# A macaron block with a selective scan: softplus in one function, folds moved, product pairs added in one transfer

**Profiler page.** One profiled execution on the slowest core, in us unless ns is written; L12 is line 12 of the kernel. 1 busy time (PEld: TensorE's weight loads), 2 busy tenths in 40 slices (PEclk: granted clock), 3 DMA queues, 4 the chain that ended last, 5 costly groups with the idle time before them and its releaser, 6 DMA issues.

```text
span 835.1 us, 14030 instructions
## 1 busy us (share of the span) xinstructions
PE 656.1 (79%) x4946; PEld 538.0 (64%) x4946; DVE 678.4 (81%) x1089; ACT 555.2 (66%) x1165; POOL 662.1 (79%) x517
## 2 busy tenths in 40 slices
PE   4698595278879898888889889889889887147688
PEld 4486484166768676776678667767678766136567
DVE  4952799789978997898969996998789896899721
ACT  5662755866796768765895678676976597366141
POOL 0351498999899989989899989998999989699211
PEclk9898798779999999999999998999999999669889
DMA  9400269767865978396848795697839682897400
GB/s 362 134 1 8 95 153 204 175 136 158 187 153 125 204 170 185 65 214 134 188 104 185 152 192 138 137 192 167 189 83 216 146 183 71 186 197 147 89 1 26
DMA packets 42726, 122.12 MB, mean 146 GB/s; under 512 B 5920, under 2 KB 14880, under 8 KB 42656
## 3 DMA queue, kind: packets, MB, share of 16 engines
q0 software_dynamic: 19152, 69.74, 43.8%
q1 hardware_dynamic: 23504, 51.49, 20.5%
HBM read 47.03 MB, written 4.46 MB: 62 GB/s over the span
## 4 chain that ended last, share of the span: by engine, by line
POOL 32%; PE 22%; DVE 17%; ACT 12%; issue 12%; DMA 4%; DVEq 0%; POOLq 0%; ACTq 0%
PE work L428 15%; POOL shared L1215 13%; DVE states L988 10%; POOL hid_lo L1199 7%; POOL shared L1228 6%; PE stat L428 6%; DMA shared<-shared 4%; DVE shared L999 3%; ACT decay L787 2%; PE decay L428 1%; POOL shared L316 1%; DVE q L1033 1%; ACT q L805 1%; ACT tanh L725 1%; POOL sp_t L310 1%
## 5 line engine op out<-in xcount | busy, mean ns | idle before, releaser
L428 PE MATMUL work<-x_hi,q 128*128 128x256 f16 x1408 | 327.0, 281 | 41.0 <-DVE hid L954 22.7
L1215 POOL TENSOR_TENSOR shared<-shared,b_row 128x1024 f32<-128x1024 f32 x127 | 351.0, 2780 | 5.4 <-DVE states L988 4.6
L428 PE MATMUL work<-x_lo,q 128*128 128x256 f16 x1408 | 326.2, 281 | 0.0
L988 DVE TENSOR_TENSOR_SCAN states<-decay,last_state,shared 128x256 f32<-128x256 f32 x448 | 302.4, 737 | 8.4 <-ACT decay L787 2.4
L787 ACT ACTIVATE decay<-shared,a_neg 128x256 f32<-128x256 f32 x512 | 220.7, 468 | 85.4 <-DVE states L988 81.3
L1199 POOL TENSOR_TENSOR hid_lo<-hid,hid_hi 128x256 f16<-128x256 f32 x176 | 147.0, 1245 | 58.3 <-ACT hid_hi L733 58.1
L428 PEld LDWEIGHTS work<-x_hi,q 128*128 128x128 f16 x1408 | 142.7, 101 | 69.4 <-DVE hid L954 29.6
L428 PE MATMUL work<-hid_hi,q 128*128 128x256 f16 x693 | 165.2, 284 | 25.2 <-POOL hid_lo L1199 21.3
L1228 POOL DMA_DIRECT2D shared<-shared x126 | 152.9, 1218 | 20.2 <-DMA shared<-shared 19.3
L428 PE MATMUL work<-hid_lo,q 128*128 128x256 f16 x693 | 164.9, 284 | 0.0
L999 DVE TENSOR_TENSOR shared<-states,c_row 128x1024 f32<-128x1024 f32 x128 | 155.7, 1217 | 7.9 <-DVE states L988 0.5
(11 more groups left out here) (116 smaller groups left out, 709.1 us busy)
## 6 DMA issues: line engine op xcount, KB each, us to landing
shared<-shared POOLq DMA_DIRECT2D x133, 512.0 KB, 6.7
b_row<-bc_dram SPq DMA_DIRECT2D x32, 512.0 KB, 4.7
c_row<-bc_dram SPq DMA_DIRECT2D x32, 512.0 KB, 6.1
x_in<-xT SPq DMA_DIRECT2D x8, 512.0 KB, 7.6
outT<-shared SPq DMA_DIRECT2D x7, 512.0 KB, 3.4
shared<-w1T SPq DMA_DIRECT2D x4, 704.0 KB, 7.5
shared<-w2T SPq DMA_DIRECT2D x4, 704.0 KB, 11.7
shared<-w3T SPq DMA_DIRECT2D x3, 768.0 KB, 13.4
```

The lines of the kernel that those rows point to most:

```text
L428: return nc.tensor.matmul(out, lhsT, rhs, start=start, stop=stop)
L988: nc.vector.tensor_tensor_scan(out=states[:, k, :], data0=decay[pair][:, k % 2, :], data1=dbx[:, g % DBX_RING, k, :], initial=state, op0=A ...
L1215: nc.gpsimd.tensor_tensor(dbx[:, g % DBX_RING, :, :], u[:, par, :, :], bcast(b_row[:, group % 2, n % ROWS, :]), ALU.mult).then_inc(dbx_don ...
```

**Old kernel.**

| what | before |
|---|---|
| median of 3 runs (lowest to highest) | 837.57 us (837.25 to 841.78) |
| the profiled execution: its own time / its span | 836.91 us / 835.1 us |
| POOL busy | 662.1 us, 79% of the span |
| DVE busy | 678.4 us, 81% |
| TensorE busy | 656.1 us, 79% |
| ACT busy | 555.2 us, 66% |
| mean granted TensorE clock | 0.92 |
| accumulating transfers issued by POOL | 133 of 512 KB |
| one chunk of the scan: from POOL's `dt*xln` at 343.73 us to the next at 435.74 us | 92.0 us |

**Reference program.**

```python
def _L0_ffn_ref(x, w1, w2, w3):
    x1 = _bitlinear(x, w1)          # x @ quantize(w1).T
    x2 = _bitlinear(x, w2)
    hidden = jax.nn.sigmoid(x1) * x2
    return _bitlinear(hidden, w3)   # hidden width 1408
...
xz = jnp.einsum('bld,kd->blk', x, W_x)
dt_raw = xz[..., :DT_RANK]                      # 128
b_ssm = xz[..., DT_RANK:DT_RANK + D_STATE]      # 16
c_ssm = xz[..., DT_RANK + D_STATE:]             # 16
dt = jax.nn.softplus(jnp.einsum('blr,dr->bld', dt_raw, W_dt) + b_dt)
a = -jnp.exp(A_log)
d_a = jnp.exp(dt[..., None] * a[None, None])
dbx = dt[..., None] * b_ssm[:, :, None, :] * x[..., None]
def step(h, inp):
    da_t, dbx_t, c_t = inp
    h = da_t * h + dbx_t
    y = jnp.einsum('bdn,bn->bd', h, c_t)
    return (h, y)
...
return y + x * D_param
...
x = x + 0.5 * ffn(layernorm(x));  x = x + attn(layernorm(x));  x = x + 0.5 * ffn(layernorm(x))
```

**Change tried.** Softplus of `z + b_dt` was computed as `relu(z) + ln(1+e) + (e - ((1+e)-1))` with `e = exp(-|z|)`, by six passes of ACT and three of POOL for a chunk (for the first chunk partly on DVE). Now one ACT function writes it for each of the four tiles, and POOL has only `u = dt*xln` left. POOL folds layer norm 0's input and layer norm 1's squares from four tiles to one ahead of TensorE's sum over the partitions. The products lie in a ring of six (before four), and one transfer of 1 MB adds an even product to `x2` and its odd neighbour to `y`; the next pair waits for it to land. The ring of `dbx` grows from 3 to 5. The tables of places differ in many entries.

```diff
-DBX_RING, PROD_RING, X_RING, Y_RING = 3, 4, 3, 2
+DBX_RING, PROD_RING, X_RING, Y_RING = 5, 6, 3, 2
...
+        def homes(c):
+
+            even, odd = c % X_RING, X_RING + c % Y_RING
+            return sums[:, even:odd + 1:odd - even, :, :]
+
         def added(c, n):
 
-            return (odd_added if n % 2 else even_added)[c % 2], 16 * (NS // 2 * (c // 2) + n // 2 + 1)
+            return pairs_added[c % 2], 16 * (NS // 2 * (c // 2) + n // 2 + 1)
...
+        def prod_pair(c, n):
+            at = (NS * c + n) % PROD_RING
+            return prod[:, at:at + 2, :, :]
...
                     if now == at(AT_PE, c, "var1"):
-                        ln_var_of(1, c + 1)
+                        ln_var_of(1, c + 1, True)
...
-                        ln_mean_of(0, c + 3, x_in[:, c % 2, :, :])
+                        ln_mean_of(0, c + 3, None, stat, c + 3)
...
             def read_z(c, m, par, bank=stat):
 
                 act.wait_ge(z_done, 2 * c + m // 2 + 1)
-                nc.scalar.activation(sp_e[:, m, :], bank[:, m % 2, :], ACT.Abs, bias=bdt[:, m:m + 1])
-                nc.scalar.activation(dt[:, par, m, :], bank[:, m % 2, :], ACT.Relu,
+                nc.scalar.activation(dt[:, par, m, :], bank[:, m % 2, :], ACT.Softplus,
                                      bias=bdt[:, m:m + 1]).then_inc(z_read, 1)
...
-                if g >= PROD_RING:
+                if g >= PROD_RING and n % 2 == 0:
                     dve.wait_ge(*added((g - PROD_RING) // NS, (g - PROD_RING) % NS))
...
-            def add_prod(c, n):
+            def add_pair(c, n):
 
                 if n == 0:
                     pool.wait_ge(down_read, 2 * ffn1_pass(c) + 2)
-                elif n == 1:
                     pool.wait_ge(d_xln_done, c + 1)
                 else:
                     pool.wait_ge(*added(c, n - 2))
-                pool.wait_ge(prod_done, NS * c + n + 1)
-                total = y(c) if n % 2 else x2(c)
-                nc.gpsimd.dma_start(total, prod_of(c, n), accum_op=ALU.add).then_inc(added(c, n)[0], 16)
+                pool.wait_ge(prod_done, NS * c + n + 2)
+                nc.gpsimd.dma_start(homes(c), prod_pair(c, n), accum_op=ALU.add).then_inc(added(c, n)[0], 16)
...
                 if not last(c):
-                    for h in due(at(AT_POOL, c, "softplus"), now):
-                        softplus_step(pool, nc.gpsimd, c + 1, 1 - par, h)
+                    if now == at(AT_POOL, c, "fold_sq1"):
+                        fold_squares(1, c + 1)
+                    if now == at(AT_POOL, c, "u"):
+                        dt_times_xln(c + 1, 1 - par)
                 if not last(c) and not before_last(c):
+                    if now == at(AT_POOL, c, "fold_x0"):
+                        pool.wait_ge(ln_var[0], c + 2)
+                        pool.wait_ge(x_loaded[c % 2], 16 * (c // 2 + 2))
+                        fold(pool, nc.gpsimd, fold_x[0], c + 3, square[0], x_in[:, c % 2, :, :])
...
                     if s == 0 and not first(c):
-                        add_prod(c - 1, NS - 1)
-                    elif s > 0 and not (last(c) and s == NS - 1):
-                        add_prod(c, s - 1)
+                        add_pair(c - 1, NS - 2)
+                    elif s > 0 and s % 2 == 0:
+                        add_pair(c, s - 2)
```

More of the change, by code:

```diff
@@ L45 @@
 AT_PE = dict(
[L46 to L51, removed]
@@ L52 @@
-    up2_last=[153, 153, 153, 153, 153, 153, 153, 153, 153, 153, 153], var0=153, var0_first=153, var1=143,
-    var1_first=153, var2=140, var2_last=153, xz=151, xz_first=153, z0=151, z0_first=153, z1=151, z1_first=153)
-AT_ACT = dict(
[L55 to L64, removed]
@@ L65 @@
-AT_DVE = dict(
[L66 to L71, removed]
@@ L72 @@
-AT_POOL = dict(
[L73 to L77, removed]
+    down1=[123, 123, 132, 141], down1_first=[122, 122, 123, 141], down2=[153, 153, 153, 153],
@@ new lines @@
+    down2_last=[153, 153, 153, 153], mean0=152, mean0_first=153, mean1=142, mean1_first=153, mean2=123,
+    mean2_last=153, spread0=153, spread0_first=153, spread1=151, spread1_first=153, spread2=133,
+    spread2_last=153, up1=[40, 80, 80, 80, 80, 92, 92, 92, 92, 101, 102],
+    up1_first=[3, 3, 3, 33, 33, 70, 70, 90, 90, 110, 111],
+    up2=[142, 143, 143, 150, 151, 151, 152, 152, 152, 152, 153],
+    up2_last=[153, 153, 153, 153, 153, 153, 153, 153, 153, 153, 153], var0=153, var0_first=153, var1=150,
@@ new lines @@
+    var1_first=153, var2=130, var2_last=153, xz=151, xz_first=153, z0=151, z0_first=153, z1=152, z1_first=153)
+AT_ACT = dict(
+    bc_read=110, bc_read_first=102, d_xln=152, d_xln_first=152, dt_raw=110, dt_raw_first=102,
+    gate1=[0, 10, 11, 20, 20, 30, 30, 31, 32, 40, 41], gate1_first=[0, 0, 0, 11, 20, 21, 21, 31, 32, 41, 42],
+    gate2=[81, 101, 110, 111, 120, 120, 130, 140, 140, 141, 150],
+    gate2_last=[70, 71, 72, 72, 81, 90, 91, 91, 101, 102, 111], hi1=[10, 12, 30, 31, 32, 32, 41, 41, 41, 41, 42],
+    hi1_first=[12, 20, 21, 22, 30, 30, 32, 41, 42, 50, 50],
+    hi2=[92, 110, 130, 131, 140, 140, 140, 141, 141, 150, 150],
+    hi2_last=[81, 81, 81, 121, 122, 122, 122, 122, 130, 130, 130], square0=130, square0_first=130, square1=72,
+    square1_first=81, square2=50, square2_last=30, std0=141, std0_first=140, std1=90, std1_first=91, std2=60,
+    std2_last=40, x_hi0=151, x_hi0_first=150, x_hi2=62, x_hi2_last=50, z_read=[112, 112, 112, 112],
+    z_read_first=[120, 120, 120, 120])
@@ new lines @@
+AT_DVE = dict(
+    centre0=130, centre0_first=130, centre1=73, centre1_first=82, centre2=50, centre2_last=23,
+    hid1=[2, 10, 13, 21, 22, 23, 32, 40, 41, 42, 43], hid1_first=[1, 2, 3, 13, 22, 30, 32, 40, 42, 43, 43],
+    hid2=[90, 103, 112, 122, 130, 130, 132, 141, 142, 150, 150],
+    hid2_last=[71, 72, 80, 82, 90, 93, 103, 110, 113, 131, 131], norm0=143, norm0_first=143, norm1=100,
+    norm1_first=101, norm2=63, norm2_last=43, recip0=142, recip0_first=142, recip1=92, recip1_first=100,
+    recip2=62, recip2_last=42, res1=[62, 71], res1_first=[72, 73], res2=[153, 153], res2_last=[151, 152])
@@ new lines @@
+AT_POOL = dict(
+    add_y=30, add_y_last=10, fold_sq0=132, fold_sq0_first=140, fold_sq1=82, fold_sq1_first=82, fold_sq2=60,
+    fold_sq2_last=31, fold_x0=120, fold_x0_first=120, lo1=[31, 40, 41, 41, 42, 52, 52, 52, 52, 52, 52],
+    lo1_first=[30, 30, 30, 32, 32, 32, 42, 42, 42, 42, 42],
+    lo2=[111, 121, 142, 142, 142, 142, 142, 142, 150, 150, 150],
+    lo2_last=[100, 102, 140, 140, 140, 140, 140, 141, 141, 141, 141], u=131, u_first=132, x_lo0=152,
+    x_lo0_first=152, x_lo2=81, x_lo2_last=61)
@@ L123, in macaron @@
         prod = carve(PROD_RING)
-        dt = carve(2)
-        u = carve(2)
         sums = carve(X_RING + Y_RING)
@@ L139, in macaron @@
         gam = sb("gam", [P, 3])
-        minus_one = sb("minus_one", [P, 1])
+        idle_softplus = sb("idle_softplus", [P, 1])
         idle_tanh = sb("idle_tanh", [P, 1])
@@ L144, in macaron @@
         x_in = sb("x_in", [P, 2, KD, TC])
-        sp_l = sb("sp_l", [P, KD, TC])
+        dt = sb("dt", [P, 2, KD, TC])
+        u = sb("u", [P, 2, KD, TC])
         xln = sb("xln", [P, KD, TC])
@@ L163, in macaron @@
         bc_dram = nc.dram_tensor("bc_dram", (2, BC, TC), F32, kind="Internal").ap()
-        sp_e = sb("sp_e", [P, KD, TC])
-        sp_t = sb("sp_t", [P, KD, TC])
         decay = [pb(f"decay{i}", [P, 2, TC]) for i in range(2)]
@@ L190, in macaron @@
         half_hi, half_lo = sem("half_hi"), sem("half_lo")
-        first_abs = sem("first_abs")
-        first_exp, first_ln, first_w_done = sem("first_exp"), sem("first_ln"), sem("first_w_done")
-        first_tail, first_dt, first_u = sem("first_tail"), sem("first_dt"), sem("first_u")
+        first_u = sem("first_u")
         first_dbx = sem("first_dbx")
@@ L223, in macaron @@
         z_done, z_read = sem("z_done"), sem("z_read")
-        sp_plus1 = sem("sp_plus1")
-        sp_exp, sp_w, sp_ln, sp_tail = sem("sp_exp"), sem("sp_w"), sem("sp_ln"), sem("sp_tail")
         u_done, d_xln_done = sem("u_done"), sem("d_xln_done")
@@ L232, in macaron @@
         prod_done, state_saved = sem("prod_done"), sem("state_saved")
-        even_added = [sem("even_prods_added_even_chunk"), sem("even_prods_added_odd_chunk")]
-        odd_added = [sem("odd_prods_added_even_chunk"), sem("odd_prods_added_odd_chunk")]
+        pairs_added = [sem("prod_pairs_added_even_chunk"), sem("prod_pairs_added_odd_chunk")]
         y_added = sem("y_added")
@@ L300, in bcast @@
             return row.unsqueeze(1).to_broadcast([P, KD, TC])
[L302 to L316, removed]
         def token_half(j):
@@ L627, in beside_scan @@
                         pe.wait_ge(z_read, KD * (c + 2))
-                        pe.wait_ge(x_loaded[c % 2], 16 * (c // 2 + 2))
-                        ln_mean_of(0, c + 3, x_in[:, c % 2, :, :])
+                        ln_mean_of(0, c + 3, None, stat, c + 3)
                     if now == at(AT_PE, c, "var0"):
@@ L757, in read_z @@
```

(64 more changed lines are left out.)

**Outcome.** New time over old: 0.9751, so faster.

The changed kernel takes 818.18 us (median of 4 runs, 816.97 to 819.79) against 838.8 us for the kernel before (4 runs, 837.25 to 841.78): a ratio of 0.9751 with a 95% interval of 0.9716 to 0.9786. It is faster by 2.5%. The profiled executions stand at 836.91 us before (span 835.1) and 819.79 us after (span 818.0), 17.1 us apart.

The account below looks back on a forecast made before the run. No engine alone was taken to bound the scan: POOL was fullest (91.6 of 100 us) and all four engines waited for one another. 837.6 - 17.5 (boundaries) - 4 (first chunk) + 1 (end) gave about 817 us, range 798 to 838.

Parts of the forecast that it names:

- The first chunk's head: Before the first scan, where the softplus chain through ACT and DVE lies directly ahead: 4 us gained.
- POOL relieved of 3 to 10 us a chunk: Per chunk on POOL: softplus steps lose 7.2 us, folds add 4.0, fewer issues save 0 to 7.0; chunk 92 us.
- 2.5 us for each of seven boundaries, 17.5 us in all: At chunk boundaries only 2.5 us each arrives, as DVE and TensorE stand 4 to 5 us behind POOL.
- One function less on ACT and fewer matmuls help a little: At the chunk's end, one Softplus on ACT and fewer small float32 TensorE matmuls shorten waits a little; no separate size.
- The pairs: On POOL, eight fewer transfer issues a chunk: 7.0 us saved if issue cost stays, nothing if it grows with bytes.
- The rival, a serial chain of 1 MB transfers as the pace: In each chunk, landings of 12.5 us or more stall POOL: near 855 us; chance of slower by over 0.5%: 0.16.
- The end, forecast as 1 us lost to the larger transfer: At the kernel's end, one larger transfer must land before the last sums: 1 us lost.

**Why the prediction was right, and where a term was off.**

The forecast was 817 us with a range of 798 to 838; 818.18 us was measured. The direction and the sum held. Not every term did, and that the sum met within 1.2 us is in part luck: one term was too large, one too small.

The main cause of the measured gain, some 20 us, is the softplus in one function. Put alone into the kernel before, it brought 10.8 us (826.82 against 837.66 us; 5.7 to 14.7 by its interval). In its profiled execution 7.7 us lie ahead of the first product of the scan, where `abs, exp, load a table, ln` on ACT and six passes for each half on DVE stood in a row; in the changed kernel the decays of the first step end 7.2 us earlier. The other half of the gain came with the pairs, the folds, the larger rings and the new places. With the pairs undone the changed kernel took 6.9 us more, with the folds undone 6.8 us more, and over half of each lay in a stage that they do not touch. The rings and the places were not tried alone, and what they give stays open.

What follows goes by stretches between two marks: the starts of DVE's product with a row of C at the first step of each chunk of the scan.

*The first chunk's head, forecast as 4 us.* Mechanism right, size too small: 6.2 us in the changed kernel's trace, 7.7 us with the softplus alone. The 4 us were not worked out from rows. The trace of the kernel before has two table loads of 1.28 us on this way and that of the changed kernel one, and DVE's passes for the second half made the second pair of decays wait until 95.26 us. The Trainium skill, on the page "ScalarE: Activation LUTs", section "What ACT_TABLE_LOAD costs", gives about 1283 ns for a load, and the trace agrees (1.28 us for each). It also gives a drain of about 1380 ns with it; in this trace the load starts 0.02 us after the pass ahead of it and the decay starts 0.02 us after the load, so no such time is seen here.

*POOL relieved of 3 to 10 us a chunk.* Right. The three passes took 7.2 us away and the folds added 4.0. The eight fewer issues were worth 4.5 us by the length of their records (0.88 us for 512 KB, 1.20 us for 1 MB), and some 3.5 us by where the next instruction starts (0.61 and 0.78 us behind): the cost of an issue neither stayed nor doubled. That makes 6.7 to 7.7 us. The Trainium skill, on the page "DMA: Bandwidth & Descriptors", section "Anatomy of one DMA — SWDGE (gpsimd) path", calls the generation of descriptors small and variable; the 0.17 to 0.32 us for the second half megabyte agree.

*2.5 us for each of seven boundaries, 17.5 us in all.* This is the step that was mis-sized. Chunk 0 gave 3.7 us and chunks 1 to 6 gave 7.5 us together: 11.2 us. The forecast said that DVE and TensorE stand close behind POOL, and took 2.5 of POOL's 3 to 10 us as arriving; it also went by one chunk of 92 us, the longest, where the mean of chunks 1 to 6 was 89.4 us. Showing that POOL is the fullest engine does not show that its time is on the path: with the single softplus alone, 7.2 us a chunk less on POOL made chunks 1 to 6 shorter by 0.4 us each, and POOL waited instead for ACT's `hid_hi` and squares (16.7 and 14.2 us in 400). What ends a chunk is the handover to the next: layer norm 0 of a later chunk with its folds and its standard deviation, the last hidden tiles, 68 matmuls of the down projection in 7.60 us, the residual, the next scan. In the changed kernel the down projection is the largest wait of DVE (25.1 us in 400); with half of its matmuls left out, chunks 1 to 6 took 3.0 us less each, though at a lower granted clock. POOL's time counts where it delays a piece of this handover. In the new order it does: three added passes of 7.1 us in all in front of `dt*xln` made the kernel 33.1 us slower, 5.1 us in chunk 0 and 4.1 us in each of the next six. There DVE's wait for the standard deviation of layer norm 0, whose fold stands behind the passes, grew from 3.6 to 22.1 us in 400. With the whole long softplus in the new order the kernel was 53.0 us slower, and DVE's wait for ACT's `tanh`, behind the longer work of ACT, grew from 6.0 to 33.5 us. So the relief is needed by the new order more than it is a gain by itself. Why the old order could bear the old passes, and the new one could not, stays open.

*One function less on ACT and fewer matmuls help a little.* With the two new folds undone the kernel took 6.8 us more, but only 2.8 us of this lie where they act (chunk 0, where DVE's wait for TensorE's mean grew from 3.5 to 6.4 us), and 3.6 us in the last stage, where the same matmuls ran at a lower granted clock.

*The pairs.* Undone, they cost 6.9 us; the profiled execution was 5.6 us longer, 4.0 us in chunks 1 to 6 and 3.5 us with the clock of the last stage, while its head was 1.3 us and the rest 0.6 us shorter. The forecast had the pairs as part of POOL's relief; that their 4.0 us come by this way was not shown.

*The rival, a serial chain of 1 MB transfers as the pace.* It did not set the pace. It needed a landing of 12.5 us or more; the median was 8.4 us against 11 us for two steps. Single ones come that far: on the chain of work that ended last seven took 12.1 to 12.9 us, transfers make up 15% of that chain against 4% before, and POOL's waits for them rose from 11.1 to 16.5 us in 400. Yet with single transfers in two chains again, where POOL waited 0.7 us for them, chunks 1 to 6 were 0.7 us longer and not shorter. So the long landings cost less than the pairs bring; that they cost nothing is not shown.

*The end, forecast as 1 us lost to the larger transfer.* Chunk 7 lost 2.2 us (72.7 to 75.0), and the stage behind the last product gained 1.9 us: 0.3 us net. The larger transfer explains little of the loss, since chunk 7 took 74.6 us with single transfers as well, and 74.5 us with nothing but the softplus changed. The gain goes with the clock (0.96 and 0.70 in the first 20 us, where the kernel before had 0.79 and 0.66).

In sum 6.2 + 3.7 + 7.5 - 2.2 + 1.9 is the 17.1 us between the two profiled executions. The forecast's 20.5 us stands beside 20.6 us between the medians: the head was taken too small and the boundaries too large, and the 3.5 us by which the medians differ more than the profiled executions are in no row of the two traces.

**What to carry to other kernels.**

Busy shares of four engines near 90% do not say whose time is on the path; the pieces where one stage hands over to the next do, and so does a run that loads one engine with idle passes at one place. When such a run has slowed the kernel, compare the waits of the engine that runs the main work: the chain of work that ended last named the down projection, while the wait that had grown was another. A chain of small passes that hops between engines cost most here where nothing else could run, at the head (7.7 us, against 0.4 us in a later chunk); look for it there first. When a part is undone and the time moves, look in which stretch it moved: here over half of two such differences lay in a stage that the part never touches.

**What the runs showed of the hardware.**

- An accumulating transfer of 1 MB within SBUF holds POOL's queue for 0.78 us, by the start of the next instruction, against 0.61 us for 512 KB (their records are 1.20 and 0.88 us long), and lands in 8.4 us (median) beside the row loads. The 512 KB transfer that adds `y` is issued right behind a pair and landed in 11.0 us (240 to 640 us), later than the larger one ahead of it.
- In POOL's timeline the records of consecutive instructions overlap and grow while POOL runs without a wait: the issues at 353.76, 356.68 and 359.58 us in the kernel before show 1.19, 1.51 and 1.82 us, though each next instruction starts 0.6 to 0.7 us behind. Even the record of a first issue after a wait, 0.88 us, is longer than that, so an issue on POOL is better priced from start to start than by its record.
- The last stage of the kernel differs in length with the same work: 46.5 us after, 47.5 us with the softplus alone, 48.4 us before, 50.0 and 50.1 us with single transfers and without the folds. Between the shortest and the two longest it follows the granted clock (16 float32 matmuls in 3.72, 6.62 and 6.72 us after 3.2 us of idleness in all three). What the engine had done before differed little: from 20 to 10 us ahead of the last product it was busy 4.1 us after and 4.5 and 4.7 us in the other two, in the 10 us ahead of it 7.0 us in all three. What decides between the levels there stays open.
